# Four adapters in a row: the order in which the first transfers are issued, and from which queue

### What does this kernel compute?

```python
x = x + L0(x, language_id)   # h = relu(x @ W1[id] + b1[id]); layernorm(x + h @ W2[id] + b2[id]) * gamma[id] + beta[id]; 64 hidden
x = x + L1(x, type_id)       # two gated ffns of 1024 hidden, gelu(x @ Wi0) * (x @ Wi1) @ Wo,
                             # one of the chosen expert and one shared, mixed by a softmax gate from the first token
x = x + L2(x, subject_id)    # x @ W[id].T + b[id], 256 x 256
x = x + L3(x, subject_id)    # gelu(x @ W1 + b1) @ [W2 | We[id]] + [b2 | be[id]], 1024 hidden
```

### What was edited?

In ScalarE's program the issue of the ids moves ahead of the issue of x of chunk 0. The issue of x of chunk 1 leaves SyncE's program, where it stood behind the first constants of layer 0, and goes to ScalarE's, behind its first activation (the one that loads the table of Sqrt). Semaphores and waits stay as they are.

```diff
             load_l0(0, sp.value_load(ids[0:1, LANG:LANG + 1], min_val=0, max_val=l0_c.shape[0] - 1))
-            load_x(1)
             sp.wait_ge(ids_landed, 16)
             tid = [read_id(TYP, l1_e.shape[0])]
             load_first(0)
...
+            act.dma_start(ids_s[:], ids[:]).then_inc(ids_landed, 16)
             act.dma_start(xs[:, 0], x[0]).then_inc(x_landed[0], 16)
-            act.dma_start(ids_s[:], ids[:]).then_inc(ids_landed, 16)
             act.wait_ge(eps_ready, 1)
             act.activation(scrap[:], eps[:], ACT.Sqrt)
+            act.dma_start(xs[:, 1], x[1]).then_inc(x_landed[1], 16)
             l0_relu_c(0)
             l0_add_beta(0)
             first_deviation(0)
```

### What did one profiled run look like?

The page is one execution under the profiler, slowest core; times in us unless marked ns, Lnnn a source line. Parts: engine busy times, 40 slices in busy tenths (PEclk is TensorE's granted clock), DMA queues, the critical chain, the costliest instruction groups (busy, mean ns, idle before and its releaser), DMA issues.

```text
span 388.6 us, 4823 instructions
## 1 busy us (share of the span) xinstructions
PE 383.3 (99%) x1724; PEld 314.0 (81%) x1724; DVE 197.6 (51%) x306; ACT 171.3 (44%) x257; POOL 107.3 (28%) x78
## 2 busy tenths in 40 slices
PE   8999999999999999999999999999999999999996
PEld 7687887787888888888888888888888888888885
DVE  1874784366957576475433233575533332345522
ACT  3774745562264332554323432574432243454542
POOL 0565533644970999702000000500200000000000
PEclk9999999999999999999999999999999999999999
DMA  6956222100340222000100000000100000000101
GB/s 220 338 182 195 83 83 91 49 24 25 95 135 31 76 88 56 1 0 3 52 0 2 0 0 2 0 0 3 55 0 2 0 0 2 0 0 2 54 0 56
DMA packets 10456, 19.45 MB, mean 50 GB/s; under 512 B 3778, under 2 KB 4930, under 8 KB 10434
## 3 DMA queue, kind: packets, MB, share of 16 engines
q1 hardware_dynamic: 10288, 18.63, 15.2%
q10 hardware_dynamic: 146, 0.52, 0.4%
HBM read 17.05 MB, written 2.10 MB: 49 GB/s over the span
## 4 chain that ended last, share of the span: by engine, by line
PE 97%; DVE 1%; ACT 0%; issue 0%; DVEq 0%
PE ps L385 30%; PE ps L386 30%; PE ps L387 30%; PE ps L466 1%; PE ps L453 1%; PE ps L399 1%; PE ps L412 1%; DVE z L817 1%; PE ps L439 1%; PE ps L428 0%; PE ps L422 0%; PE ps L487 0%; PE ps L488 0%; PE ps L493 0%; DVE xs L825 0%
## 5 line engine op out<-in xcount | busy, mean ns | idle before, releaser
L867 DVE TENSOR_TENSOR hid<-ps,hid 128x512 f32<-128x512 f32 x64 | 44.2, 690 | 91.9 <-PE ps L387 82.6
L731 ACT ACTIVATE hh<-hid 128x512 fp32r<-128x512 f32 x64 | 40.4, 632 | 97.5 <-DVE hid L867 97.5
L875 DVE TENSOR_TENSOR hl<-hid,hh 128x512 fp32r<-128x512 f32 x64 | 56.4, 881 | 35.9 <-ACT hh L731 35.4
L727 ACT ACTIVATE hid<-ps 128x512 f32<-128x512 f32 x64 | 38.2, 597 | 53.8 <-PE ps L387 52.4
L967 DVE TENSOR_TENSOR hl<-hid,hh 128x512 fp32r<-128x512 f32 x32 | 23.3, 727 | 39.8 <-ACT hh L761 39.8
L754 ACT ACTIVATE hid<-ps,l3b 128x512 f32<-128x512 f32 x32 | 22.1, 690 | 35.3 <-PE ps L387 35.2
L385 PE MATMUL ps<-x1h,eh 128*128 128x512 f32 x96 | 37.5, 391 | 0.0
L387 PE MATMUL ps<-x1l,eh 128*128 128x512 f32 x96 | 37.4, 389 | 0.0
L385 PE MATMUL ps<-x1h,sh 128*128 128x512 f32 x96 | 37.3, 389 | 0.0
L386 PE MATMUL ps<-x1h,sl 128*128 128x512 f32 x96 | 37.3, 389 | 0.0
L387 PE MATMUL ps<-x1l,sh 128*128 128x512 f32 x96 | 37.3, 389 | 0.0
(11 more groups left out here) (138 smaller groups left out, 764.1 us busy)
## 6 DMA issues: line engine op xcount, KB each, us to landing
raw<-l_e SPq DMA_DIRECT2D x16, 384.0 KB, 3.1
raw<-l_s SPq DMA_DIRECT2D x8, 384.0 KB, 3.0
out<-xs SPq DMA_DIRECT2D x8, 256.0 KB, 2.1
raw<-l_w SPq DMA_DIRECT2D x8, 224.0 KB, 2.5
xs<-x SPq DMA_DIRECT2D x3, 512.0 KB, 5.0
z<-x_tok SPq DMA_DIRECT2D x3, 512.0 KB, 7.3
xs<-x ACTq DMA_DIRECT2D x1, 512.0 KB, 3.1
g0s<-g SPq DMA_DIRECT2D x1, 512.0 KB, 6.0
```

The source lines that it names most:

```text
L727: act.activation(hid[:, s % 2], up[s % 2][:, 0], ACT.Gelu_apprx_tanh).then_inc(l1_gelu, 1)
L731: act.activation(hh[:, slot(i, s)], hid[:, s % 2], ACT.Copy).then_inc(l1_hi, 1)
L867: dve.tensor_tensor(hid[:, s % 2], up[s % 2][:, 1], hid[:, s % 2], ALU.mult).then_inc(l1_mul, 1)
L875: dve.tensor_tensor(hl[:, slot(i, s)], hid[:, s % 2], hh[:, slot(i, s)].bitcast(F32), ALU.subtract).then_inc(l1_split, 1)
```

### How long did it take before?

| | |
|---|---|
| time, median of 3 runs | 389.74 us (389.71 to 390.52) |
| profiled execution: its time, its span | 390.42 us, 388.6 us |
| TensorE busy | 383.3 us (99% of the span) |
| VectorE, ScalarE, GpSimd busy | 197.6, 171.3, 107.3 us |
| TensorE busy in the stretch 12 to 16 us | 3.44 of 4.00 us |
| TensorE busy in the stretch 16 to 40 us | 24.00 of 24.00 us |
| share of the DMA engines busy, 4.5 to 6 us, 6 to 9 us | 0.93, 0.97 |
| granted TensorE clock | 1.00 of full speed |

### What was expected?

The prediction took the kernel as bound by TensorE (383.3 of 388.6 us busy), with head shifts carried nearly one for one. Late x of chunk 0 added 0.45 us to 389.74 us, giving 390.2 us, range 389.5 to 391.0.

### What happened to the run time?

The kernel needs nearly the same time, 0.21% more.

| | before | after |
|---|---|---|
| time, median of 21 runs | 389.81 us (389.64 to 390.52) | 390.62 us (390.35 to 391.32) |
| ratio to before | | 1.0021, 95% interval 1.0015 to 1.0027 |
| span of the profiled execution | 388.6 us | 388.8 us |
| its own time | 390.42 us | 390.65 us |

The kernel became slower by 0.81 us. The two profiled spans differ by only 0.2 us: the execution of before that was profiled, at 390.42 us, lies near the upper end of that kernel's times, the one of after at its median.

What follows compares the result with a forecast made beforehand.

Steps and rivals of the forecast that it cites:

- the one term of the sum: Head of the kernel: x of chunk 0 landing later behind the ids, +0.45 us on 389.74 us.
- the term that was put at nothing: Head, constants of layer 0: sharing DMA engines with x of chunk 1, taken as mostly hidden.
- The step that carried the sum: First eight products: x of chunk 0 lands 0.4 to 0.5 us later, delaying everything behind; some 0.1 us may hide under warm-up.
- The step on contention: Constants of layer 0, landing at 6.3 us, wanted at 6.59 us: contention mostly hidden; if held back over 1 us, 390.8 us.
- the later start: First products on x of chunk 0: starting 0.4 us later, giving the constants that much more slack.
- The issue time: ScalarE's queue: x of chunk 1 would be issued just before the constants of layer 0, themselves issued at 3.51 us.
- The earlier ids and weights: SyncE's queue: ids land sooner, weights start up to 1 us earlier, but early experts' weights wait in their buffers anyway.

### Why was the prediction only partly right?

**The main cause: the constants of layer 0 land late.** The 512 KB of x of chunk 1, now issued on ScalarE's queue at 1.76 us, need the same DMA engines as the 194.5 KB of constants that SyncE's queue fetches. From 2.6 to 5 us ScalarE's queue took 95.4% of the engines' time and no packet of SyncE's moved; before the change it was 29.0%. The constants took 3.9 us to land instead of 2.4 and landed at 6.5 to 6.7 us instead of 5.9, and where TensorE waits for them its first product that needs them starts 0.14 us behind. Moving x of chunk 1 alone cost as much as the whole change's 0.81 us (390.72 us beside 389.87 us, ratio 1.0021, interval 1.0012 to 1.0030), and so did another 512 KB put in the same place with x of chunk 1 left alone (390.98 us beside 390.17 us, ratio 1.0021, interval 1.0012 to 1.0031). In two profiles of the changed kernel in which TensorE's clock was full early, from 4.3 and 4.1 us on, TensorE waits 0.80 and 0.93 us for exactly this transfer. With x of chunk 1 held back until the constants had landed, and all else as in the changed kernel, they took 2.88 us and landed at 5.47 us. The Trainium skill, "DMA: Bandwidth & Descriptors", section "Issuing engines are not separate DMA queues", says that transfers started by different engines run on the same 16 DMA engines and interleave. This trace agrees that they share the engines, with 2.4 us that became 3.9 us; packets of both queues are found from 5 to 5.5 us (36 of ScalarE's, 34 of SyncE's), and before that ScalarE's alone.

**Direction, size and range.** Forecast were 390.2 us, a range of 389.5 to 391.0 us, and most likely a difference within 0.2%. Measured were 390.62 us and a ratio of 1.0021, interval 1.0015 to 1.0027: inside the range and in the expected direction, but nearly twice the 0.45 us that was summed, and just over the edge of the 0.2%, where the forecast had put a chance of 0.27. That the number fell in the range is luck: the one term of the sum was nearly absent, and the term that was put at nothing made the difference.

**The step that carried the sum was mis-assigned.** It said that x of chunk 0, issued 0.54 us later behind the ids, delays everything by 0.4 to 0.5 us. With that swap alone the kernel took 390.10 us beside 389.87 us, ratio 1.0005, interval 0.9996 to 1.0014; the interval leaves room for 0.45 us, but the traces show no such delay of the identity products. The weight load of the first identity product did start later in the changed kernel, at 4.68 instead of 4.24 us, but the warm-up products kept TensorE busy anyway: the identity products began at 4.71 us instead of 4.67, and with the swap alone at 4.67. Only where the clock was full from 4.1 us on, and the warm-up done sooner, did TensorE wait 0.26 us for x of chunk 0, and then 0.93 us for the constants. Before the change x of chunk 0 had landed at 0.74 + 3.1 = 3.84 us: "to landing" counts from the start of an issue. The prediction added the 0.38 us of issuing as well, found 4.22 us beside a weight load at 4.24 us, and took that coincidence for a wait.

**The step on contention had the mechanism and not its size.** It named the constants, x of chunk 1 beside them on another queue, and a slack of 0.3 us plus 0.4 us from the later start, and called the cost mostly hidden. The later start was not there (0.04 us). The 0.3 us came from a landing at 6.3 us, with the 0.39 us of issuing counted again; the constants landed at 5.9 us. And the slack was that of an execution in which TensorE's clock became full late, at 7.1 us. In it the identity products took 1.92 us and hid everything that landed before 6.4 us. With the clock full sooner they can be done by 5.9 us, and then the landing of the constants is the floor. As an estimate for the span: 5.9 + 0.14 + 381.9 = 387.9 us before, and 6.5 + 0.14 + 381.9 = 388.5 us after. The shortest spans among the timed executions were 387.8 and 388.5 us. This would also explain why the two profiles differed by 0.2 us and the medians by 0.8 us: before the change an early clock shortened the run, after it TensorE only waited longer for the constants.

**The issue time was wrong.** The prediction placed the issue of x of chunk 1 just before that of the constants, which was at 3.51 us. It came at 1.76 us, while ScalarE's table load (1.69 to 2.97 us) was still running. Making it wait for the table did not help: the constants then landed at 7.37 us and the kernel took 391.27 us beside 390.17 us (ratio 1.0048, interval 1.0032 to 1.0065).

**What held.** The earlier ids and weights gave nothing back: the first weights are issued at 3.94 instead of 5.32 us, and in the two first profiles from the first product with the constants on both kernels take 382.1 us. From there on a shift is carried to the end one for one.

**What stays open.** No kernel was found that keeps x of chunk 1 on ScalarE's queue and gets the 0.8 us back. Held back until the constants had landed, x of chunk 1 let them land 2.88 us after their issue, but came itself at 12.5 us and cost 4.4 us in all (394.18 us, ratio 1.0118). Why holding it back by 1.5 us made the constants later than issuing it at once, and how much of the 0.8 us the swap adds, was not settled: with the swap alone one profile shows the constants issued 0.9 us earlier than before and yet landing at 6.78 us, while its median was 0.23 us over before's.

### What carries over to other kernels?

A small transfer that the first products wait for should be under way with as little beside it as can be; giving a large one a queue of its own does not keep it out of the small one's way, and being issued 0.63 us earlier did not here either. Before a slack is read from one profile, compare that execution's time with the median: here it was one of the longest, and its slack hid what others pay. And check from which end of the issue a landing time counts before a coincidence of two moments is taken for a wait.

### What did the runs show of the hardware that was not expected?

- A DMA issue on ScalarE's queue that stands behind an activation in the program went out at 1.76 us, while the table load ahead of that activation ran from 1.69 to 2.97 us. Only a semaphore held it back, to 3.22 us.
- SyncE's read of one id from DRAM took 1386 ns with packets of x of chunk 0 moving beside it (69.4% of the engines' time from 1.6 to 2.07 us) and 469 ns with hardly any (0.2%), which moved the issue of the constants by 0.92 us.
- The moment at which the granted clock becomes full varied from 4.1 to 7.3 us over executions whose warm-up began at 1.09 us each time. The Trainium skill, "TensorE: Matmul & The Clock Gate", Part 1, section "What's actually happening", says that this moment varies from run to run, since it is not tied to the start of the kernel; the traces agree, with 4.1 and 7.3 us in two executions of the same changed kernel.
- With x of chunk 1 held back until the constants had landed, a stall of 2.41 us on it, at about 10.1 to 12.5 us, was followed by a stretch at a mean granted clock of 0.57 (12 to 16 us), with the half level from 12.4 to 15.8 us.
